# Slice sums as one-pass products of split operands, issued in the step after

### What does this kernel compute?

```python
x = x + gnn(layernorm(x), adj, ...)             # adj: 8192 x 8192, int32
x1n = layernorm(x)
xm = (x1n @ W_x.T + b_x)                        # 8 heads x 64
sw = softmax((xm @ W_slice.T + b_slice) / temp) # 8 heads x 64 slices, per node
st = einsum('bhnc,bhng->bhgc', fx, sw) / (sw.sum(2) + 1e-5)[..., None]   # fx = x1n @ W_fx.T + b_fx
...                                             # a small mixer over the 64 slices, then back to the nodes with sw
```

### Which lines change?

The slice sums of all blocks but the last two become sums of three one-pass float32r products: lower rows with upper weights, upper rows with lower weights, upper with upper. GpSimd makes the upper and lower half of the rows (`rowH`, `rowL`) and the upper half of the weights (`swH`, a pair of tiles at a time), VectorE the lower half of the weights (`swL`). The six products of tiles 0 and 1 stand at slot 0 of the following step, ahead of its first adjacency product, those of tiles 2 and 3 at slot 6. ScalarE's second softmax exponential moves from slot 27 to 28, the second row sum and the second weights from 29 to 30, and the store of the weights from the end of the step to slot 4 of the next. Step 2 and the tail are written out accordingly; some semaphores are merged, and two small buffers of the mixer share another place.

```diff
-EXPS = (22, 27)
-SUMS = (24, 29)
-WEIGHTS = (24, 29)
+EXPS = (22, 28)
+SUMS = (24, 30)
+WEIGHTS = (24, 30)
 SLICES = (27, 28, 31, 31)
+ROWS_SPLIT = 9
+ROUNDS = (28, 31)
+LOWER = (31, 4)
+SPLIT_SLICES = (0, 6)
...
+            def split_rows(e):
+
+                wait_pool(s_x1n, e + 1)
+                wait_pool(s_sl, PAIR * e + 1)
+                pool.tensor_copy(rowH[:, :, :], x1n[:, :, :]).then_inc(s_rw, 1)
+                wait_pool(s_rw, 2 * e + 1)
+                pool.tensor_tensor(rowL[:, :, :], x1n[:, :, :], rowH[:, :, :].bitcast(F32), ALU.subtract).then_inc(s_rw, 1)
+
+            def round_weights(e, a):
+
+                wait_pool(s_sw, TA * e + PAIR * a + PAIR)
+                wait_pool(s_sl, PAIR * e + a + 1)
+                pool.tensor_copy(swH[:, :, :], sw[:, PAIR * a:PAIR * a + PAIR, :]).then_inc(s_swH, 1)
...
 # ScalarE, the stream
-                with act.Fori(2, NSB) as s:
+                def stream(s, behind):
                     for n in range(NG):
                         second(s - 2, n)
                         first(s - 1, n)
+                        if n == NAT and behind > 2:
+                            store_sw(s - 3)
                         evacuate(s, n)
-                    store_sw(s - 2)
...
 # TensorE
+            def split_slices(e, p):
+
+                pe.wait_ge(s_rw, 2 * e + 2)
+                pe.wait_ge(s_swL, PAIR * e + p + 1)
+                for i in range(PAIR):
+                    a = PAIR * p + i
+                    mm(pST[:, :], rowL[:, a, :], swH[:, i, :], start=False, stop=False)
+                    mm(pST[:, :], rowH[:, a, :], swL[:, i, :], start=False, stop=False)
+                    last = mm(pST[:, :], rowH[:, a, :], swH[:, i, :], start=False, stop=False)
+                last.then_inc(s_sl, 1)
...
-                        if behind > 1 and n < NG - 1:
+                        if behind > 2 and n in SPLIT_SLICES:
+                            split_slices(s - 3, SPLIT_SLICES.index(n))
+                        if behind > 1:
                             second(s - 2, n, s)
...
 # TensorE, the tail
+                split_slices(d - 1, 0)
                 turn_x1n(d)
                 turns(2)
                 logits(d, 0, e)
                 turns(2)
                 logits(d, 1, NSB)
+                split_slices(d - 1, 1)
...
 # VectorE
+                def lower_weights(self, a):
+                    dve.wait_ge(s_swH, PAIR * self.e + a + 1)
+                    tts(swL[:, :, :], sw[:, PAIR * a:PAIR * a + PAIR, :], swH[:, :, :].bitcast(F32), ALU.subtract)\
+                        .then_inc(s_swL, 1)
...
+                    if n == LOWER[0] and not self.general:
+                        self.lower_weights(0)
...
+                        if second > 1 and n == LOWER[1]:
+                            Second(s - 3).lower_weights(1)
...
 # VectorE, the tail
                 b.lower_half()
+                Second(NSB - 3).lower_weights(1)
                 a.log_factor()
```

More of the change, by code:

```diff
@@ L158, in gnn_ffn @@
         xin = sb("xin", [P, TA, D])
+        over = ExitStack()
+        rowH = sb("rowH", [P, TA, D], F32R, over)
+        over.close()
         hp = sb("hp", [P, TA, D])
@@ L215, in gnn_ffn @@
         gs.close()
+        split = ExitStack()
+        sb("below_split", [P, 16384], F32, split)
+        swH = sb("swH", [P, PAIR, H * G], F32R, split)
+        swL = sb("swL", [P, PAIR, H * G], F32R, split)
+        rowL = sb("rowL", [P, TA, D], F32R, split)
+        split.close()
         top = ExitStack()
-        sb("below_top", [P, 18552], F32, top)
+        sb("below_top", [P, 18944], F32, top)
         fc = sb("fc", [P, DI], F32, top)
-        heads = sb("heads", [P, DI], F32, top)
         cw = sb("cw", [P, 6, 3], F32, top)
@@ L292, in gnn_ffn @@
         least = ab(HD)
-        yT = z6(KC)
-        yq = z6(KC)
+        heads = ab(DI)
+        yT = heads[:, 0:KC * G].rearrange("p (a b) -> p a b", a=KC)
+        yq = heads[:, KC * G:DI].rearrange("p (a b) -> p a b", a=KC)
         rms = ab(G)
@@ L380, in gnn_ffn @@
         s_bn = sem("x1_statistics_ready")
-        s_fk = sem("sinh_factor_kept")
         s_is = sem("isolated_rows_ready")
@@ L411, in gnn_ffn @@
         s_st = sem("st_product")
+        s_rw = sem("x1n_rows_split")
+        s_swH = sem("swH_ready")
+        s_swL = sem("swL_ready")
+        s_sl = sem("split_slices_done")
         s_zero = sem("zeroes_made")
@@ L450, in gnn_ffn @@
         s_gw = sem("V_scaled")
[L451 to L458, removed]
+        s_lp = sem("last_block_halves_by_tensor")
+        s_la = sem("last_block_halves_by_act")
+        s_ld = sem("last_block_halves_by_dve")
+        LP_AGGREGATE, LP_TURNED = (1, 2), 3
+        LA_EXP, LA_HIGH = (1, 2), 3
+        LD_SCALES, LD_ELU, LD_X1N, LD_LOW = (1, 2), 3, 4, 5
         chl = sem("dve_last_chain")
@@ L716, in keep_factor, with slice_weights @@
                 pool.tensor_copy(dst, c4[:, R_F, :]).then_inc(s_pl, 1)
-            def slice_weights(e, a):
+            def split_rows(e):
[8 more added lines that the diff above has]
+                pool.tensor_copy(swH[:, :, :], sw[:, PAIR * a:PAIR * a + PAIR, :]).then_inc(s_swH, 1)
+            def slice_weights(e, a, general=False):
                 sw = slice_buffer(e)
@@ L722, in slice_weights @@
                     wait_pool(s_swo, 16 * e)
-                    wait_pool(s_st, e)
+                    if general:
+                        wait_pool(s_st, e)
+                    else:
+                        wait_pool(s_swL, PAIR * e)
                 wait_pool(s_rs, PAIR * e + a + 1)
@@ L734, in first, with second @@
                     sigmoid_roots(e)
-            def second(e, n):
+            def second(e, n, general=False):
                 if n == 3:
@@ L740, in second @@
                     keep_factor(e)
+                if n == ROWS_SPLIT and not general:
+                    split_rows(e)
                 if n in WEIGHTS:
-                    slice_weights(e, WEIGHTS.index(n))
+                    slice_weights(e, WEIGHTS.index(n), general)
+                if n in ROUNDS and not general:
+                    round_weights(e, ROUNDS.index(n))
             def prepare_mixer():
@@ L801, in _ @@
                     first(0, n)
-                with pool.Fori(1, NSB - 1) as e:
+                with pool.Fori(1, NSB - 2) as e:
                     for n in range(NG):
@@ L806, in _ @@
                 d, e = NSB - 2, NSB - 1
+                for n in range(ROUNDS[1]):
+                    first(d, n)
+                    second(d - 1, n)
                 deviation(d)
                 keep_factor(d)
+                round_weights(d - 1, 1)
                 prepare_bias()
@@ L827, in _ @@
                     for n in range(NG):
-                        second(e, n)
+                        second(e, n, True)
                 prepare_mixer()
@@ L992, in _ @@
                         first(s - 1, n)
+                        if n == NAT and behind > 2:
+                            store_sw(s - 3)
                         evacuate(s, n)
-                    store_sw(s - 2)
+                stream(2, 2)
+                with act.Fori(3, NSB) as s:
+                    stream(s, 3)
                 d, e = NSB - 2, NSB - 1
@@ L1002, in _ @@
                 copy_acc(e, False)
+                load_x(e)
                 store_x1(d)
-                load_x(e)
+                store_sw(d - 1)
                 act.wait_ge(s_x1, e)
                 for h in range(2):
-                    act.wait_ge(s_rd2, h + 1)
+                    act.wait_ge(s_ld, LD_SCALES[h])
                     for i in range(PAIR):
@@ L1011, in _ @@
                                               scale=c4[:, R_RS, a:a + 1])
-                    last.then_inc(s_ex2, 1)
+                    last.then_inc(s_la, 1)
                 copy_x1nH(d)
                 for h in range(2):
-                    act.wait_ge(*((s_y, NSB) if h else (s_y2, 1)))
+                    act.wait_ge(*((s_y, NSB) if h else (s_ld, LD_ELU)))
                     for a in range(PAIR * h, PAIR * h + PAIR):
@@ L1029, in _ @@
                 copies(2)
-                act.wait_ge(s_xT2, 1)
-                act.activation(x1nH[:, 0:PAIR * P], half_bank(0), ACT.Copy).then_inc(s_xH2, 1)
+                act.wait_ge(s_lp, LP_TURNED)
+                act.activation(x1nH[:, 0:PAIR * P], half_bank(0), ACT.Copy).then_inc(s_la, 1)
                 act.wait_ge(s_x1T, NSB)
@@ L1229, in logits @@
                 if isinstance(e, int) and e == NSB - 1 and a == 0:
-                    pe.wait_ge(s_xL2, 1)
+                    pe.wait_ge(s_ld, LD_LOW)
                 else:
@@ L1268, in zero_slices @@
                 pe.wait_ge(s_wc, 1)
-                mm(pST[:, :], zeros[:, :], WcH[:, :].bitcast(F32), start=True, stop=False)
+                mm(pST[:, :], zeros[:, :], WcH[:, :].bitcast(F32), start=True, stop=False).then_inc(s_sl, 1)
             def slices(e, a):
@@ L1280, in slices @@
```

(63 more changed lines are left out.)

### Where does the old version spend its time?

One profiled execution on the slowest core, in us unless ns is written; L12 is line 12 of the kernel. 1 busy time (PEld: TensorE's weight loads), 2 busy tenths in 40 slices (PEclk: granted clock), 3 DMA queues, 4 the chain that ended last, 5 costly groups with the idle time before them and its releaser, 6 DMA issues.

```text
span 949.7 us, 18557 instructions
## 1 busy us (share of the span) xinstructions
PE 899.0 (95%) x5957; PEld 702.4 (74%) x5957; DVE 700.0 (74%) x1438; ACT 695.0 (73%) x1157; POOL 205.2 (22%) x153
## 2 busy tenths in 40 slices
PE   6769999999999999999999999999999999789998
PEld 6646677777777777777777767676767776569998
DVE  6999466878787878787868696969696966954334
ACT  5358698878787878888888888888888887633331
POOL 0063001222221313131313131313131404400000
PEclk9769999999999999999999999999999999899999
DMA  6958999999999999999999999999999986036862
GB/s 201 357 212 338 409 406 408 385 383 396 395 393 398 394 397 396 396 395 394 393 397 389 401 382 410 377 413 379 413 380 412 380 342 219 38 109 240 294 220 90
DMA packets 92744, 326.04 MB, mean 343 GB/s; under 512 B 7816, under 2 KB 13320, under 8 KB 88864
## 3 DMA queue, kind: packets, MB, share of 16 engines
q1 hardware_dynamic: 85936, 301.41, 82.7%
q10 hardware_dynamic: 6768, 24.12, 6.3%
HBM read 301.39 MB, written 24.12 MB: 343 GB/s over the span
## 4 chain that ended last, share of the span: by engine, by line
PE 68%; DVE 21%; issue 6%; ACT 3%; POOL 1%; DMA 1%; ACTq 0%; DVEq 0%; SPq 0%; POOLq 0%
PE acc L1111 38%; PE pair L1111 11%; PE tp L1194 9%; PE pST L1111 5%; DVE mask L1596 5%; DVE r L1831 3%; PE tp L1513 2%; DVE lg L1833 2%; ACT adjT L963 2%; DVE r L1840 2%; DVE vst L1555 1%; DVE xst L1549 1%; PE tp L1262 1%; DMA xs<-in_x_dram 1%; DVE glo L1872 1%
## 5 line engine op out<-in xcount | busy, mean ns | idle before, releaser
L963 ACT ACTIVATE adjT<-tp 128x1024 fp32r<-128x1024 uint8 x512 | 493.3, 1034 | 79.9 <-PE acc L1111 51.7
L1111 PE MATMUL acc<-adjT,ghi 128*128 128x512 f32 x1024 | 432.0, 422 | 14.3 <-ACT adjT L963 10.4
L1111 PE MATMUL acc<-adjT,glo 128*128 128x512 f32 x1024 | 402.2, 393 | 0.0
L1596 DVE TENSOR_SCALAR mask<-adj 128x2048 uint8<-128x2048 int32 x256 | 337.1, 1327 | 56.9 <-PE tp L1194 53.6
L1111 PEld LDWEIGHTS acc<-adjT,ghi 128*128 128x128 f32 x1024 | 193.1, 189 | 64.7 <-ACT adjT L963 22.9
L1111 PEld LDWEIGHTS acc<-adjT,glo 128*128 128x128 f32 x1024 | 193.7, 189 | 35.9 <-issue 3.6
L1194 PEld LDWEIGHTS tp<-identb,mask 128*128 128x128 bf16 x2048 | 117.3, 98 | 74.7 <-issue 62.4
L1194 PE MATMUL tp<-identb,mask 128*128 128x128 bf16 x2048 | 159.6, 221 | 2.1 <-DVE flag L1686 2.1
L726 POOL TENSOR_TENSOR sw<-es,r 128x1024 f32<-128x1024 f32 x29 | 76.5, 2638 | 171.8 <-DVE r L1842 170.6
L698 POOL TENSOR_TENSOR c<-c,expo 128x8 f32<-128x8 f32 x16 | 26.2, 1637 | 265.7 <-ACT c L881 261.4
L1831 DVE TENSOR_REDUCE r<-pair 128x16 f32<-128x1024 f32 x28 | 34.1, 1218 | 48.9 <-PE pair L1111 48.9
(11 more groups left out here) (366 smaller groups left out, 993.8 us busy)
## 6 DMA issues: line engine op xcount, KB each, us to landing
adj<-in_adj_dram SPq DMA_DIRECT2D x128, 2048.0 KB, 13.2
slice_weights_scratch<-sw ACTq DMA_DIRECT2D x15, 1024.0 KB, 9.3
swl<-slice_weights_scratch SPq DMA_DIRECT2D x9, 1024.0 KB, 6.4
inT<-slice_weights_scratch SPq DMA_DIRECT2D x6, 1024.0 KB, 6.8
xs<-in_x_dram SPq DMA_DIRECT2D x16, 256.0 KB, 6.7
xin<-in_x_dram ACTq DMA_DIRECT2D x16, 256.0 KB, 7.0
x_scratch<-x ACTq DMA_DIRECT2D x16, 256.0 KB, 6.5
out_dram<-lg SPq DMA_DIRECT2D x16, 256.0 KB, 2.5
```

Source lines behind the costliest of these rows:

```text
L963: act.activation(adjT[:, n % NAT, :], tp8[m % NTP][:, n % GPM, :], ACT.Copy, bias=-FLOOR)\
L1111: return pe.matmul(out_ap, lhsT, rhs, start=start, stop=stop)
L1596: ts(mask[:, h % NMB, :, :], adjb[q % NBUF].rearrange("p (a h j) -> p a h j", a=TA, h=MPQ)[:, :, h % MPQ, :], 0, FLOOR, ALU.is_gt, ALU.add ...
```

### How fast was the old version?

| what | value |
|---|---|
| median of 3 runs | 952.45 us (951.35 to 956.42) |
| profiled execution, its own time | 951.47 us |
| profiled execution, span | 949.7 us |
| PE busy | 899.0 us, 95% |
| DVE busy | 700.0 us, 74% |
| ACT busy | 695.0 us, 73% |
| POOL busy | 205.2 us, 22% |
| mean DMA rate over the span | 343 GB/s |

### What was expected?

TensorE was taken to set the pace, busy 45.77 of about 46.4 us a step. About 1.25 us a step, 16 over 13 steps, became 19 to 20 with step 2 and tail; less 3 us, 936 us, range 928 to 949.

### Did it help?

About level: a run takes 0.42% more time than it did.

| | before | after |
|---|---|---|
| median of 10 runs | 952.55 us (950.07 to 956.42) | 955.66 us (954.07 to 959.65) |
| ratio to before | | 1.0042, 95% interval 1.0025 to 1.0059 |
| profiled execution, its own time / span | 951.47 / 949.7 us | 959.65 / 957.9 us |

What follows compares the result with a forecast made beforehand.

Steps and rivals of the forecast that it cites:

- One-pass products are cheaper: Slice sums on TensorE: twelve one-pass products cost 2.76 us against 3.44 for four plain ones, saving 0.68 us in 13 steps.
- The gap of 0.59 us: TensorE's wait at slot 27 for an evacuation behind ScalarE's second exponential; most of it to go with the exponential one slot later.
- The sum of these two terms: Cheaper products and the gap at slot 27, with the store's wait leaving ScalarE's step boundary: about 1.25 us a step.
- I take off 3 us: Deduction for two more VectorE passes, about 2.4 us of 9.8 idle, some 6 us on GpSimd, and more DMA traffic.
- The way to a slower kernel: Longer GpSimd and VectorE chain makes masks or lower weights late by 2 us a step: 960 us; slower by over 0.5%: 0.11.
- Step 2 and the tail: Step 2 loses its slice sums, about 2.5 us; 1.72 us ahead of the tail moves there, less up to 1.2 for a subtraction.
- some 406 GB/s fit: DMA in a full step goes from 396 to about 406 GB/s, which just fits, as step 1 shows 407.

### Why was the prediction wrong?

The main cause: the change holds a gain, and a wait of its own takes it back. The gain lies in the moves that came with it: with the second exponential, the second sums and weights and the store moved alone, and the slice sums left plain, the kernel took 937.80 us against 953.52 before (0.9837, interval 0.9808 to 0.9866), and a step 45.30 us instead of 46.44. What the split added on top is TensorE's wait of 1.42 us at slot 0 of every step, for the lower half of the weights that VectorE makes. The sum closes: 46.44 - 1.14 for the moves - 0.13 for the split without waits + 1.42 for the wait = 46.59 us; measured 46.62. The second loss is the tail: from the last copy of the accumulator to the end it took 151.3 us before, 149.0 with the moves alone and 154.6 after the change.

- **One-pass products are cheaper.** Six were to cost 1.38 us in place of two plain ones at 1.72, 0.68 us a step less. The price was right, 1.39 us in the chain. But the gain is not 0.68: with both waits removed, the kernel with split operands took 45.17 us a step, the one with plain products and the same moves 45.30, so 0.13 us. From transposes to transposes of TensorE the rest can be read. Without products at slot 28, that distance was 2.65 us there instead of the usual 2.36, as ScalarE's evacuation behind the exponential comes just too late; the plain products had filled that hole. At the start of a step it was 3.96 us with six products of 1.39 us in it, so 2.57 without them, against 2.34 with the moves alone; why was not traced.
- **The gap of 0.59 us goes with the exponential's move.** Right, and too small: the moves gave 1.14 us a step. The 0.59 us was counted from a modelled end of a product. From the transposes at slot 26 to those at slot 28 it took 4.08 us before and 3.23 with the moves alone, so the gap was worth 0.85 us:

```profile
465.41 0.62 PE L1194 MATMUL tp<-identb,mask 128*128 128x128 bf16 x8
469.49 0.62 PE L1194 MATMUL tp<-identb,mask 128*128 128x128 bf16 x8
```

```profile
462.60 0.62 PE L1199 MATMUL tp<-identb,mask 128*128 128x128 bf16 x8
465.83 0.62 PE L1199 MATMUL tp<-identb,mask 128*128 128x128 bf16 x8
```

  Another 0.24 lay at the start of a step, where from the first transposes to the next it took 2.58 us before and 2.34 with the moves alone; which of the moves gave it was not run apart.
- **The sum of these two terms came out by luck.** Forecast at 1.25 us a step, it was 1.27 with both waits away (46.44 to 45.17 us): the moves gave about twice their share, the products a fifth of theirs.
- **The step that failed: "I take off 3 us" for two more passes on VectorE, set against its 9.8 us of idle time in a step.** The wait that they made took 1.42 us in a step, 18.7 us in all. Idle time summed over a step says nothing of the place where the pass stands. The first pair's subtraction stands at slot 31 and TensorE wants it at slot 0, with GpSimd's product of the second weights just started beside it: 2.92 us instead of 1.2. With GpSimd held until the subtraction was done, it took 1.21 us and the wait at slot 0 went. Moving the subtraction ahead did the same. In both, a second wait of 0.85 us came up, for the second pair at slot 6, and a step fell only to 46.2 us; with the first subtraction moved ahead and the second pair's products put at slot 8, a step fell to 45.17 us and the kernel took 940.13 us. VectorE was late at two places, not full.
- **The way to a slower kernel** that the prediction named, lower weights late by 2 us a step, was the right mechanism, with 1.42 us measured. It had a chance of 0.11 for slower by over 0.5%, and 0.15 went to within 0.5%, where the measured 0.42% lies. The row that should have raised these chances was in the trace of before, where VectorE's masks meet the same product:

```profile
469.92 4.00 DVE L1596 TENSOR_SCALAR mask<-adj 128x2048 uint8<-128x2048 int32 x2
470.18 2.65 POOL L726 TENSOR_TENSOR sw<-es,r 128x1024 f32<-128x1024 f32 x1 [2.69 <-DVE r L1842]
```

  Two masks take 2.35 us otherwise. A pass put next to that product had to be priced with it.
- **Step 2 and the tail.** Forecast were 2.5 us off step 2 and a tail about even. Steps 1 and 2 together gave 1.5 us. The tail lost 3.3: four layernorm passes took 2.67 us beside GpSimd's rounding, 1.11 before, and VectorE reached them late. With both waits of TensorE away, holding the rounding back as well brought the passes back to 1.11 us and the tail from 156.7 to 155.6, still 4.3 us above before; the rest was not traced.
- **DMA.** The forecast that some 406 GB/s fit was right: 405 and 407 GB/s in steps of 45.3 and 45.2 us, with TensorE busy throughout.

The Trainium skill, page "SBUF — State Buffer", section "Who interferes with whom", says that a VectorE instruction with two SBUF inputs contends with a GpSimd instruction that reads SBUF. The trace agrees: the subtraction, 1.21 us by itself, ended 1.08 us after GpSimd's product, as if it had begun only then. The same section of the Trainium skill says that the order of issue, not the shape, decides who blocks. The trace agrees here too: the product in its turn had started 0.26 us into a mask of VectorE, and took 2.65 us; next to reductions, in the tail of before, it took 1.90.

### What carries over to other kernels?

Price a new pass where it will stand: beside what runs on the other engines at that moment, and against the slot where its result is wanted; an engine's idle time per step is no budget. When a change moves several things, time the moves without the main part: here they alone gave 15.7 us, while the part that the change is named for, even with its waits removed, gave 0.13 us a step and made the tail longer, from 149.0 to 156.7 us. After a wait has been removed look for the next one behind it, before the theory is dropped.

### What did the runs show of the hardware that was not expected?

Beside a GpSimd tensor product of 2.65 us, VectorE's subtraction of two SBUF operands took 2.92 us instead of 1.2, and two masks (one SBUF operand, int32 to uint8) 4.00 instead of 2.35. A mask that had started 0.2 us ahead of the product kept its 1.23 us, and the product took 2.79 instead of 1.90. A reduction that read PSUM kept its 1.22 us in the midst of that product. In the trace of before:

```profile
462.70 1.23 DVE L1596 TENSOR_SCALAR mask<-adj 128x2048 uint8<-128x2048 int32 x1
462.90 2.79 POOL L726 TENSOR_TENSOR sw<-es,r 128x1024 f32<-128x1024 f32 x1 [9.58 <-DVE r L1842]
463.85 1.22 DVE L1831 TENSOR_REDUCE r<-pair 128x16 f32<-128x1024 f32 x1
```

The product in the tail of before, as a group (durations in ns, first and last start):

```profile
L726 POOL TENSOR_TENSOR sw<-es_late,r_late x1: 1903/1903/1903, 824.0 to 824.0; 128x1024 f32<-128x1024 f32 x1
```
